# One cast and twelve on-chip transfers per image for the masked queries, and short products padded to full height, in a fused embedding, attention and expert layer

### Which function is being tuned?

```python
h = _L0_tok_ref(x, W, b, pos_emb)              # patches @ W.T + b + pos: 121 x 192
h = concatenate([h, txt], axis=1)              # 249 x 192
h = h + attn(layernorm(h))
h = h + ffn(layernorm(h))
# attn: B, N, C = x.shape; H = 12, Dh = 16
h = fq_act(x @ fq_weight(w_qkv).T + b_qkv, s_a1)          # 8-bit levels
q, k, v = split(h)
attn = fq_act(einsum('bhnd,bhmd->bhnm', q, k) * Dh ** -0.5, s_attn)
attn = log_int_softmax(attn, s_attn)                      # powers of two
o = fq_act(einsum('bhnm,bhmd->bhnd', attn, v), s_a2)
return fq_act(o @ fq_weight(w_proj).T + b_proj, s_a3)
# ffn: softmax gate, top 4 of 8 groups, top 4 of 16 experts
act = silu(xt @ Wu + bu) * (xt @ Wg + bg) * w_full
y = act @ Wd + w_full @ bd + silu(xt @ sWu + sbu) * (xt @ sWg + sbg) @ sWd + sbd
```

### What was edited?

The short products are given full height: `v_add`, `p_add` and `ones` get 128 partitions (the first two zero beyond three rows), the last router block uses a 128-row weight slice with zero rows (`GW[:, 3]`), and the last embedding block takes 116 rows as the others do. The masked queries become a persistent tile `qz`, zeroed once in the setup; per group, GpSimd casts the queries once into `qb`, and SyncE issues four transfers, each of which copies one head's 32 partitions from `qb` to the place in `qz`. The score product waits for these transfers. `ORDER` is another list throughout: it contains the new stage `qzload`, begins at another place of the cycle (shifts of some stages differ by one for that) and has stages at other places on all engines; of it only entries near the new stage and the padded products are shown.

```diff
--- before.py
+++ after.py
@@ -110,11 +110,11 @@
         pT = sb("pT", [P, GROUPS, D], BF16)
         p_scale = sb("p_scale", [P, D])
         p_bias = sb("p_bias", [P, D])
-        v_add = sb("v_add", [SPLIT, D], BF16)
-        p_add = sb("p_add", [SPLIT, D], BF16)
+        v_add = sb("v_add", [P, D], BF16)
+        p_add = sb("p_add", [P, D], BF16)
         parts = sb("parts", [SPLIT, SPLIT, D], BF16)
         left = sb("left", [SPLIT, D])
-        ones = sb("ones", [SPLIT, P], BF16)
+        ones = sb("ones", [P, P], BF16)
         scales = sb("scales", [P, 4])
         rscales = sb("rscales", [P, 4])
         cst = sb("cst", [P, 24])
@@ -153,7 +153,7 @@
         BD = sb("BD", [SPLIT * QUAD, SPLIT, D], BF16)
         pick = sb("pick", [SPLIT * QUAD, E1, P], BF16)
         gw_rows = sb("gw_rows", [P, 3, E])
-        GW = sb("GW", [P, 3, E], F16)
+        GW = sb("GW", [P, 4, E], F16)
         gb2 = sb("gb2", [P, 2, E])
         bias2 = sb("bias2", [P, 2, E])
         ident = sb("ident", [P, P], BF16)
@@ -176,6 +176,7 @@
         xT = sb("xT", [P, 3, COLS], F16)
         qk8 = sb("qk8", [P, QK, TOKENS], I8)
         qz = sb("qz", [P, HEADS, TOKENS], BF16)
+        qb = sb("qb", [P, GROUPS, TOKENS], BF16)
         kb = sb("kb", [P, GROUPS, TOKENS], BF16)
         v8 = sb("v8", [P, 2, D], I8)
         vb = sb("vb", [P, 2, HEADS, QUAD], BF16)
@@ -229,6 +230,7 @@
         st_done, mv_done, ve_done, rs_done, xn_done, hx_done, xs_done, xt_ps, xt_done = (
             [sem(f"{what}{n}") for n in range(1, 3)] for what in (
                 "st", "mv", "ve", "rs", "xn", "hx", "xs", "xtps", "xt"))
+        qz_in = [sem(f"qz_in{n}") for n in range(GROUPS)]
         txt_in = [sem(f"txt_in{n}") for n in range(2)]
         img_in, y_out, emb, h_done, qk_ps = (
             sem(n) for n in ("img_in", "y_out", "emb", "h_done", "qk_ps"))
@@ -258,7 +260,7 @@
 
         LOADS = 3 + 4 + QK * PER * 3 + 8 + 4 + 20 + 2 + 4 + 6 + 4
         LATE_LOADS = E1 * SPLIT
-        VSETUP = 105
+        VSETUP = 106
         RT = 22
 
 
@@ -301,55 +303,56 @@
         block = ctx.enter_context(nc.Block())
 
         ORDER = [
...
-            ("conv", -1, 0), ("score", -1, 0), ("share", -2, 3), ("sum", -2, 4), ("act", -4, 4),
...
-            ("v", -1, -1), ("down", -4, 8), ("vq", -1, -1), ("outcast", -2, 0), ("expo", -1, 1),
-            ("result", -4, -1), ("score", -1, 4), ("outcast", -2, 1), ("sum", -1, 0), ("sum", -1, 1),
...
-            ("alpha", -1, 0), ("project", -2, -1), ("peak", -1, 3), ("prq", -2, -1), ("alpha", -1, 1),
...
-            ("store", -4, -1), ("embed", 0, -1), ("quant", -1, 5), ("r_rest", -3, -1), ("silu", -3, 1),
...
+            ("project", -3, -1), ("prq", -3, -1), ("score", -2, 5), ("share", -2, 1), ("sum", -2, 2),
...
+            ("stats2", -3, -1), ("below", -2, 3), ("embed", -1, -1), ("quot", -2, 3), ("mean2", -3, -1),
...
+            ("r_biased", -3, -1), ("qkq", -1, 4), ("conv", -1, 0), ("gate", -4, 6), ("mmU", -4, 8),
+            ("weigh", -2, 2), ("qzload", -1, 0), ("low", -2, 3), ("u", -2, 5), ("r_pairs", -3, -1),
...
+            ("mmG", -4, 7), ("score", -1, 0), ("turnp", -2, 1), ("expo", -2, 5), ("down", -4, 4),
...
+            ("below", -1, 0), ("low", -2, 4), ("peak", -1, 1), ("qzload", -1, 1), ("score", -1, 2),
...
+            ("qzload", -1, 2), ("value", -2, 4), ("silu", -3, 2), ("square", -1, 2), ("mmU", -3, 3),
+            ("power", -1, 2), ("expo", -1, 1), ("copyp", -2, 5), ("score", -1, 4), ("value", -2, 5),
+            ("v", -1, -1), ("gate", -3, 2), ("silu", -3, 3), ("outcast", -2, 1), ("expo", -1, 2),
...
         ]
         STEPS = range(B - min(shift for _, shift, _ in ORDER))
 
@@ -442,6 +445,12 @@
                                 rows = slice(q * CROW + c * C, q * CROW + (c + 1) * C)
                                 sp.dma_start(img[rows, p0:p0 + n, PAD - q:PAD - q + SIDE],
                                              src).then_inc(img_in, 16)
+                    elif stage == "qzload":
+                        hold(cv_done, GROUPS * i + k + 1)
+                        hold(s_ps, UNITS * (i - 1) + 2 * k + 2)
+                        for m in range(PER):
+                            rows = slice(m * QUAD, (m + 1) * QUAD)
+                            sp.dma_start(qz[rows, k * PER + m, :], qb[rows, k, :]).then_inc(qz_in[k], 16)
                     elif stage == "txtload":
                         hold(h2_done, i - 1)
                         sp.dma_start(h[i % 2][0:TEXT, 0, :], txt[i, :, :]).then_inc(txt_in[i % 2], 16)
@@ -456,7 +465,7 @@
         def _(pool):
             nc_ = nc.gpsimd
             for a in (img, w_rows, p_rows, bd_rows, qk_bias, p_int, vb, h[0], h[1], h2[0], h2[1], yout, w3,
-                      identf, ident, ident16, pick, ob, x2s, tokW_cols, UGB):
+                      identf, ident, ident16, pick, qz, ob, x2s, tokW_cols, UGB, v_add, p_add, GW):
                 nc_.memset(a[:], 0.0)
             for a in (quad, w_scale, p_scale_col, ones):
                 nc_.memset(a[:], 1.0)
@@ -496,9 +505,8 @@
                     if stage == "conv":
                         wait(qk_q, QK * i + GROUPS + k + 1)
                         wait(s_ps, UNITS * (i - 1) + 2 * k + 2)
-                        for m in range(PER):
-                            nc_.tensor_scalar(qz[:, k * PER + m, :], qk8[:, k, :], quad[:, m:m + 1],
-                                              cc(C_B0), ALU.mult, ALU.add)
+                        wait(qz_in[k], 16 * PER * i)
+                        cast(qb[:, k, :], qk8[:, k, :])
                         cast(kb[:, k, :], qk8[:, GROUPS + k, :]).then_inc(cv_done, 1)
                     elif stage == "vconv":
                         wait(v_q, i + 1)
@@ -684,6 +692,7 @@
                 link(ts(UG[:, b], ug_rows[b][:], LIFT, None, ALU.mult))
                 link(ts(GW[:, b, :], gw_rows[:, b, :], LIFT, None, ALU.mult))
             link(ts(UGB[0:REST], ug_rows[1][0:REST], LIFT, None, ALU.mult))
+            link(ve.tensor_copy(GW[0:REST, 3, :], GW[0:REST, 1, :]))
             for b, p0 in ((1, REST), (2, 0)):
                 for dst, src in ((UG[p0:P, b], ug_rows[b][p0:P]), (GW[p0:P, b, :], gw_rows[p0:P, b, :])):
                     if len(dst.shape) == 4:
@@ -749,9 +758,9 @@
                     if s:
                         link(tt(left[:], left[:], parts[:, s - 1], ALU.subtract))
                     link(ve.tensor_copy(parts[:, s], left[:]))
-                link(ts(dst[:], parts[:, 0], identf[0:SPLIT, 0:1], None, ALU.mult))
+                link(ts(dst[0:SPLIT, :], parts[:, 0], identf[0:SPLIT, 0:1], None, ALU.mult))
                 for s in range(1, SPLIT):
-                    link(stt(out=dst[:], in0=parts[:, s], scalar=identf[0:SPLIT, s:s + 1], in1=dst[:],
+                    link(stt(out=dst[0:SPLIT, :], in0=parts[:, s], scalar=identf[0:SPLIT, s:s + 1], in1=dst[0:SPLIT, :],
                              op0=ALU.mult, op1=ALU.add))
 
             link(ve.reciprocal(left[:], v_scale[0:SPLIT, :]))
@@ -1020,7 +1029,7 @@
                         pe.wait_ge(img_in, 16 * 2 * K * (i + 1))
                         take_x(h_done, i + 1)
                         for c in range(CPAIRS):
-                            n = CROW + CK if 2 * c + 1 < K else CK
+                            n = CROW + CK
                             a = mm(pX[0:PATCHES, 0:D], img[0:n, :, 2 * c:2 * c + (PG - 1) * K + 1:K],
                                    tokWT[0:n, c, :], start=c == 0, stop=c == CPAIRS - 1)
                         a.then_inc(emb, 1)
@@ -1054,7 +1063,7 @@
                         a.then_inc(v_ps, 1)
                     elif stage == "score":
                         n, g, t = NTOK[k % 2], k // 2, k % 2
-                        pe.wait_ge(cv_done, GROUPS * i + g + 1)
+                        pe.wait_ge(qz_in[g], 16 * PER * (i + 1))
                         take_s(a_done, UNITS * i + k + 1)
                         for m in range(PER):
                             a = mm(pS[0:n, m // 2, (m % 2) * TOKENS:(m % 2 + 1) * TOKENS],
@@ -1106,9 +1115,8 @@
                         take_x(lg_done, i + 1)
                         for t in range(2):
                             for m in range(BLOCKS):
-                                w = P if m < BLOCKS - 1 else REST
-                                a = mm(pX[:, t * E:(t + 1) * E], x2T[i % 2][0:w, m, t * P:(t + 1) * P],
-                                       GW[0:w, (0, 1, 2, 0, 1)[m], :], start=m == 0, stop=m == BLOCKS - 1)
+                                a = mm(pX[:, t * E:(t + 1) * E], x2T[i % 2][:, m, t * P:(t + 1) * P],
+                                       GW[:, (0, 1, 2, 0, 3)[m], :], start=m == 0, stop=m == BLOCKS - 1)
                         a.then_inc(g_ps, 1)
                     elif stage == "chosen":
                         pe.wait_ge(w3_done, i + 1)
```

More of the change, by code:

```diff
@@ L303, in fused_layer @@
         ORDER = [
[L304 to L318, removed]
@@ L319, in fused_layer @@
```

(65 more changed lines are left out.)

### What does the profiler show before the change?

The page is one execution under the profiler, slowest core; times in us unless marked ns, Lnnn a source line. Parts: engine busy times, 40 slices in busy tenths (PEclk is TensorE's granted clock), DMA queues, the critical chain, the costliest instruction groups (busy, mean ns, idle before and its releaser), DMA issues. The chain is left out here.

```text
span 3753.5 us, 97358 instructions
## 1 busy us (share of the span) xinstructions
PE 3512.5 (94%) x30764; PEld 2912.8 (78%) x30764; DVE 3529.2 (94%) x10282; ACT 3169.6 (84%) x6224; POOL 1378.5 (37%) x2219
## 2 busy tenths in 40 slices
PE   0269999999999999999999999999999999999999
PEld 0137888888888888888888888888888888888878
DVE  0579999999999999999999999999999999999995
ACT  0189889998998899899889989988998999899882
POOL 2033333434333343333334333333443343434330
PEclk9859999999999999999999999999999999999999
DMA  4100000000000000000000000000000000000000
GB/s 99 25 15 18 12 21 21 16 16 21 21 11 21 21 17 15 21 21 14 18 21 17 15 21 21 14 18 21 19 14 21 21 14 18 21 20 13 21 7 8
DMA packets 121213, 73.43 MB, mean 20 GB/s; under 512 B 15547, under 2 KB 118466, under 8 KB 120706
## 3 DMA queue, kind: packets, MB, share of 16 engines
q1 hardware_dynamic: 120706, 67.21, 7.1%
HBM read 54.89 MB, written 12.24 MB: 18 GB/s over the span
## 5 line engine op out<-in xcount | busy, mean ns | idle before, releaser
L1130 PE MATMUL pU<-x2T,UG 128*128 128x250 f16 x8704 | 1230.3, 270 | 0.3 <-DVE work L974 0.2
L1130 PEld LDWEIGHTS pU<-x2T,UG 128*128 128x128 f16 x8704 | 817.4, 97 | 124.3 <-DVE work L974 10.7
L1154 PE MATMUL pY<-WD,work 128*128 128x192 f32 (+1 forms) x4352 | 815.9, 329 | 0.0
L500 POOL TENSOR_SCALAR qz<-qk,quad,cst 128x249 bf16<-128x249 int8 x768 | 580.7, 769 | 549.5 <-ACT qk L605 541.7
L1154 PEld LDWEIGHTS pY<-WD,work 128*128 128x128 f32 (+1 forms) x4352 | 695.5, 187 | 20.9 <-DVE work L970 0.3
L913 DVE SCALAR_TENSOR_TENSOR work<-work,cst 128x249 f32<-128x249 f32 (+1 forms) x1536 | 676.7, 493 | 8.5 <-ACT work L576 7.5
L585 ACT ACTIVATE work<-work,alpha 128x249 f32<-128x249 f32 (+1 forms) x1536 | 643.7, 495 | 10.5 <-DVE work L934 3.3
L569 ACT ACTIVATE work<-a,room 128x249 bf16<-128x249 int8 (+1 forms) x1536 | 645.6, 504 | 0.8 <-POOL room L512 0.7
L1130 PE MATMUL pU<-x2T,UGB 67*128 67x250 f16 x2176 | 592.3, 272 | 0.0
L594 ACT ACTIVATE passing<-pX,cst 128x512 int16<-128x512 int16 (+3 forms) x768 | 475.6, 675 | 6.4 <-PE pO L1091 2.0
L512 POOL TENSOR_SCALAR room<-rmax,cst 128x4 f32<-128x4 f32 (+1 forms) x384 | 204.0, 531 | 745.2 <-DVE rmax L893 719.7
(11 more groups left out here) (201 smaller groups left out, 5832.8 us busy)
## 6 DMA issues: line engine op xcount, KB each, us to landing
img<-in_x_dram SPq DMA_DIRECT2D x896, 23.5 KB
img<-in_x_dram SPq DMA_DIRECT2D x768, 21.4 KB
h<-in_txt_dram SPq DMA_DIRECT2D x64, 96.0 KB, 1.9
out_dram<-yout SPq DMA_DIRECT2D x64, 96.0 KB
out_dram<-yout SPq DMA_DIRECT2D x64, 90.8 KB
WD<-in_L_ffn_Wd_dram SPq DMA_DIRECT2D x1, 1536.0 KB
work<-in_L_ffn_Wu_dram SPq DMA_DIRECT2D x2, 512.0 KB
work<-in_L_ffn_Wg_dram SPq DMA_DIRECT2D x2, 512.0 KB
```

Source lines behind the costliest of these rows:

```text
L500: nc_.tensor_scalar(qz[:, k * PER + m, :], qk8[:, k, :], quad[:, m:m + 1], cc(C_B0), ALU.mult, ALU.add)
L1130: a = mm(pU[:, s, q * EVEN:(q + 1) * EVEN], weights, x2T[i % 2][0:w, m, 0:EVEN], start=m == 0, stop=m == BLOCKS - 1)
L1154: a = mm(pY[0:n, t * 256:t * 256 + D], (act_[k % 2] if k else up[0])[:, c:c + n], WD[:, e, :], start=k == 0 and t == 0, stop=e == E - 1, s ...
```

### How long did it take before?

| quantity | value |
|---|---|
| time, median of 3 | 3751.35 us (3750.78 to 3755.88) |
| profiled execution, its own time / its span | 3755.2 us / 3753.5 us |
| PE (TensorE products) busy | 3512.5 us, 94% |
| PEld (TensorE weight loads) busy | 2912.8 us, 78% |
| DVE (VectorE) busy | 3529.2 us, 94% |
| ACT (ScalarE) busy | 3169.6 us, 84% |
| POOL (GpSimd) busy | 1378.5 us, 37% |
| DMA, hardware queue | 67.21 MB, 7.1% of 16 engines' span |

### Faster or slower?

The edit saved 2.5% of the run time.

The kernel takes 3656.11 us (3655.83 to 3657.75), against 3751.12 us for the kernel before, run beside it: ratio 0.9746, 95% interval 0.9734 to 0.9759, that is 95 us less.

The account below looks back on a forecast made before the run. The prediction took TensorE and VectorE, both full, as the bound at about 54.7 us an image; both limits falling about 1 us an image, side by side, gave 60 us less: 3,692 us, range 3,630 to 3,755.

Parts of the forecast that it names:

- Two limits at once: Steady part: VectorE (994.74 of 1000 us) and TensorE (992.74) are both full, so a gain needs both to get shorter.
- Gaps around short products cost TensorE 50 to 100 us: Weight loads of short products: padding removes 53 us of idle gaps and a similar return cost, 50 to 100 us, partly hidden.
- Masked products stretch VectorE: L904 at 128 rows: 645 against 407 ns, the extra 46 us over 192 taken as interference by GpSimd's masked products.
- VectorE falls by 40 to 70 us through the products: One GpSimd cast per group replaces four masked products; stretched VectorE operations shorten, saving an estimated 40 to 70 us.
- The new order gives or takes 20 us: Rearranged stages on all engines: the new order can add or save some 20 us.
- The way to a slower time: Score products wait for transfers, 0.7 us more in each of 192 groups: 134 us lost, about 3,825 us; slower, chance 0.17.
- Both terms: TensorE's gaps and VectorE's stretched operations: both limits fall about 1 us an image, 60 us together, not added.

### Why was the prediction right, and where its reasons were not?

The main cause of the 95 us is that both full engines got shorter work in one change. TensorE got it by the padding, which costs 81 us when it is taken out of the kernel after. VectorE's busy time fell by 110.0 us, of which about 70 us came with the new order and 36 us with the transfers. Taken one after the other, the padding alone gave nothing (3751.03 us), the new order with it gave 21 us (3729.65 us), and the transfers in place of the masked products then gave 73.5 us (3656.11 us). So the parts pay fully only together; what the new order alone or the transfers alone would give was not measured.

- **Two limits at once: right.** The prediction said that TensorE and VectorE were both full and that a gain needs both. With the padding alone the time stayed, with VectorE busy 994.67 of 1000 us. With transfers and new order but no padding the time was 3736.99 us, only 14 us below before, though VectorE had 113 us less busy time; TensorE was busy 990.95 of 1000 us and VectorE 967.72.
- **Gaps around short products cost TensorE 50 to 100 us: right.** The trace of before showed 53 us in front of the loads, and the way back to full height was assumed to cost as much, without a row for it. The measured worth of the padding, where TensorE was the limit, is 81 us. Before a load of 3 rows the loader stood 160 ns and before one of 52 rows 93 ns, but before the router's 64 rows only 25 ns. The Trainium skill, "TensorEngine Tiling (Array Packing)", section "Key Properties", says that a change of tiling mode drains the engine. The gaps at 3 and 52 rows, and none of note at 67 or 96, agree with that; why 64 rows cost so little no run here shows.
- **Masked products stretch VectorE: the wrong step.** The prediction read 645 against 407 ns for one operation as interference by GpSimd's masked products. The engine was right, the instruction wrong. With the products gone in the old order the mean was still 643 ns; with the products back in the new order it was 408 ns. The long instances (1.11 and 1.16 us for 0.41 and 0.53) lay under two GpSimd subtractions, once each per image, and cutting those from 384 to 4 elements brought the means to 412 and 539 ns. The Trainium skill, "SBUF — State Buffer", section "Who interferes with whom", says that a VectorE operation in a two-port mode and a GpSimd operation exclude each other for the length of the one that comes first. The subtractions agree with that in the main: the two VectorE operations ended 0.28 and 0.26 us after their subtraction, which is less than their own length. The masked products don't show it for this operation, which took 0.40 us beside them, and which mode it ran in no trace shows.
- **VectorE falls by 40 to 70 us through the products: too small, and by another way.** Its busy time fell by 110.0 us. About 70 us of it came with the new order while the products were still there, since that order moves the long operations out from beside the subtractions and the cast ahead of them; the prediction's sum had no such term. The transfers in place of the products gave 36 us in the new order and 0.8 us in the old one, where the new cast stretched other operations instead. That the term had the right sign is therefore partly luck.
- **The new order gives or takes 20 us: right only with the products on GpSimd.** There it gave 21.4 us. With padding and transfers in the old order, each transfer right behind its cast, the time was 3876.59 us, 125 us above before; so the order is what makes the transfers pay.
- **What the products really cost** was not foreseen. In the new order they delay a small GpSimd operation whose result ScalarE needs: ScalarE waits 129.1 us for it, and VectorE 40 us more behind ScalarE. They also stretch VectorE operations, but others than the one the prediction named: one of 1183 ns takes about 1390 ns beside them. VectorE's busy time grows by 36 us in all.
- **The way to a slower time** was real, and its number was luck. The prediction priced waits for transfers at 134 us, 0.7 us in each of 192 groups, and 3,825 us in all. In the old order TensorE waited 134.6 us, but as 2.1 us in each of 64 images, and behind about half of these waits its granted clock fell from 2.4 to 1.2 GHz, which the prediction didn't have. In the new order, in which other TensorE work stands between the transfers and the scores, the waits were 35.6 us, and the granted clock of the steady part was 1.00 of full speed.

The predicted 3692 us were 36 us too high. Both terms were too small: the sum took 60 us from both limits, where the padding was worth 81 us on TensorE and VectorE's work fell by 110 us.

### What carries over to other kernels?

Where two engines are each about 99% busy, a saving on one alone may measure as zero, as the padding did, and still be worth much (here 81 us) once the other is relieved. So test it on both sides, alone on the old kernel and taken out of the new one. Where one operation has instances of two lengths, find in the timeline what ran beside the long ones before naming a cause: a mean hides which instance it was. Work on a half-empty engine can cost far more than its busy share suggests, by whom it keeps waiting behind it and by what it stretches on another engine.

### What was not expected of the hardware?

- A GpSimd subtraction of 128x384 elements made a VectorE operation of 0.41 us last 1.11 us, while four GpSimd products in a row, 2.97 us, left the same operation at 0.40 us. The same kind of product made another VectorE operation last 1.39 us, against a mean of 1.18 us without the products.
- A three-row product between full ones cost 0.21 us more than the same product with 125 rows of zeros.
- 768 transfers of 15.6 KB within the chip's own memory landed in a median of 1.8 us each (1.7 to 3.6), about as long as a 96 KB load from HBM took (1.9 us), and raised the DMA queue's share from 7.1% to 8.9%.
- In the old order TensorE waited 2.1 us per image for these transfers. Behind 30 of the waits its granted clock fell from 2.4 to 1.2 GHz, 102 us in all, by estimate up to 51 us of TensorE time on top of the waits.
